# GpSimd adds eight scaled attention positions in four pairs, and TensorE projects five sums instead of nine positions

### What does this kernel compute?

```python
o = jnp.einsum('bhpq,bhqd->bhpd', attn, v)
o = o.transpose(0, 2, 1, 3).reshape(B * NW, P, C)     # P = 9 positions
o = o @ w_proj.T + b_proj
o = _layernorm(o, ln2_g, ln2_b)
po = o.reshape(B, NW, P, C).transpose(0, 3, 2, 1).reshape(B, C, P, Ho, Wo)
for i in range(K):
    for j in range(K):
        out = out.at[:, :, i:i + Ho, j:j + Wo].add(po[:, :, idx])
...
x = x + conv(...); t = t + ffn(...)                    # top-2 of 8 experts
x = x + conv2(...); t = t + scan over 4096 steps       # layer 1
```

### What was edited?

After its last power of a round GpSimd adds the scaled tiles 0 and 1, 2 and 3, 4 and 5, 6 and 7, in place, each pair as soon as both are scaled. TensorE projects the four sums and the ninth tile. The first pair is projected in slot 3, the second in slot 5, the third in slot 7, and the ninth tile and the fourth pair in slot 8. TensorE's wait for each scaled tile falls away, apart from those in the last slots.

```diff
+            def pair_sums(i):
+                for p in range(WINS // 2):
+                    pl.wait_ge(S["u_ready"], i * WINS + 2 * p + 2)
+                    pl.tensor_tensor(win9[:, 2 * p, :], win9[:, 2 * p, :], win9[:, 2 * p + 1, :], ALU.add)\
+                        .then_inc(S["pair_ready"], 1)
...
                 if back:
                     pl.wait_ge(S["lnB_bc"], j + 1)
                     power("lnC", rs[:], var[:], j)
+                if main:
+                    pair_sums(i)
...
+            def pair_proj(i, p):
+                pe.wait_ge(S["pair_ready"], i * (WINS // 2) + p + 1)
+                return pe.matmul(psF, wproj_g[:], win9[:, 2 * p, :], start=p == 0, stop=p == 3)
...
                         if main:
                             if n == 0:
                                 pe.wait_ge(S["vary_ready"], 3 * i + 3)
-                            pe.wait_ge(S["u_ready"], i * WINS + n + 1)
                             if n + 3 < WINS:
                                 rs_spread(i, n + 3, front)
                         if front and n == WINS - 2:
                             pe.wait_ge(S["eT_ready"], 4 * m + 2)
+                            if main:
+                                pe.wait_ge(S["u_ready"], i * WINS + WINS - 1)
                             e_spread(0, 1)
                             e_spread(1, 1)
                         if front and n == WINS - 1:
+                            if main:
+                                pe.wait_ge(S["u_ready"], (i + 1) * WINS)
                             e_spread(2, 1)
                         if main:
-                            mm = pe.matmul(psF, wproj_g[:], win[:, n // KW, n % KW, :], start=n == 0, stop=n == WINS - 1)
+                            if n in (3, 5, 7):
+                                pair_proj(i, n // 2 - 1)
                             if n == WINS - 1:
-                                mm.then_inc(S["final_mm"], 1)
+                                pe.wait_ge(S["u_ready"], (i + 1) * WINS)
+                                pe.matmul(psF, wproj_g[:], win9[:, WINS - 1, :], start=False, stop=False)
+                                pair_proj(i, 3).then_inc(S["final_mm"], 1)
```

More of the change, by code:

```diff
@@ L196, in program @@
             r_spread win_ready proj_mm sqy_ready vary_mm var_row var_turned vary_ready rsy_ready rsv_ready rc_ready cnt_ready
-            rc_turned rcT_ready rs_spread u_ready final_mm x1_ready
+            rc_turned rcT_ready rs_spread u_ready pair_ready final_mm x1_ready
             lnA_mean lnA_cent lnA_sq lnA_var lnA_v lnA_rs
```

### Where does the old version spend its time?

How to read it: one execution, slowest core, us unless ns; L and a number is a source line. 1 busy time by engine, 2 the same in 40 slices (tenths; PEclk the granted TensorE clock), 3 DMA queues, 4 the chain that set the end, 5 groups by cost and what they waited for, 6 DMA issues and landing times.

```text
span 7992.6 us, 170010 instructions
## 1 busy us (share of the span) xinstructions
PE 7175.3 (90%) x61196; PEld 3601.6 (45%) x61901; DVE 4747.1 (59%) x8044; ACT 2344.5 (29%) x6594; POOL 3579.4 (45%) x2669
## 2 busy tenths in 40 slices
PE   6899999998999899899899989899899999999998
PEld 3444444444444444444444444444444444444444
DVE  5888888888888888888888888888400000000000
ACT  1222222322222232222223222222233333333333
POOL 4665666566566656666665666566200000000000
PEclk8999999999999999999999999999899999999999
DMA  0000000000000000000000000000000000000000
GB/s 14 13 12 18 12 12 12 18 12 12 17 13 12 12 18 12 12 17 13 12 12 18 12 12 17 13 12 12 19 21 24 24 21 21 24 24 21 24 24 18
DMA packets 149313, 128.85 MB, mean 16 GB/s; under 512 B 16024, under 2 KB 116512, under 8 KB 149280
## 3 DMA queue, kind: packets, MB, share of 16 engines
q1 hardware_dynamic: 149280, 128.43, 5.2%
HBM read 78.07 MB, written 50.33 MB: 16 GB/s over the span
## 4 chain that ended last, share of the span: by engine, by line
issue 37%; PE 29%; DVE 17%; POOL 13%; DMA 2%; DVEq 0%; POOLq 0%; ACT 0%; SPq 0%; ACTq 0%
POOL prod_p L497 7%; PE ps L559 6%; POOL rsy L545 5%; PE ps L780 4%; PE ps L731 4%; PE ps L852 3%; DVE prod_d L1110 2%; DMA out<-hs 2%; PE ps L617 1%; DVE win L1226 1%; POOL hs L364 1%; PE ps L565 1%; DVE win L1354 1%; PE ps L600 1%; PE ps L606 1%
## 5 line engine op out<-in xcount | busy, mean ns | idle before, releaser
L497 POOL TENSOR_TENSOR prod_p<-q,k_pad 128x512 f32<-128x512 f32 x768 | 1172.0, 1559 | 484.1 <-DVE win L1230 474.5
L294 DVE TENSOR_SCALAR ps<-hs,tiny 128x256 f32<-128x256 f32 x128 | 93.7, 733 | 2117.4 <-ACT hs L348 2113.9
L336 PE MATMUL ps<-spread,ident_b 128*128 128x512 bf16 x3415 | 1327.5, 390 | 0.2 <-issue 0.2
L328 PE MATMUL ps<-hs,v_rec 128*32 128x8 f32 x32768 | 1017.9, 186 | 211.6 <-ACT hs L348 208.9
L348 ACT ACTIVATE hs<-ps 128x8 f32<-128x8 f32 x4096 | 728.3, 178 | 1518.4 <-PE ps L328 1518.4
L328 PEld LDWEIGHTS ps<-hs,v_rec 128*32 128x32 f32 x32768 | 644.8, 108 | 1115.3 <-ACT hs L348 1114.9
L364 POOL TENSOR_TENSOR hs<-hs 128x256 f32<-128x256 f32 x128 | 109.6, 856 | 2136.6 <-ACT hs L348 2136.6
L1345 DVE TENSOR_TENSOR ev<-ps,v_pad 128x512 f32<-128x512 f32 x1280 | 848.1, 685 | 83.0 <-PE ps L731 78.7
L731 PE MATMUL ps<-eT,spread 120*128 120x512 bf16 x2048 | 673.4, 413 | 125.5 <-DVE win L1345 105.8
L507 POOL TENSOR_TENSOR hs_a<-ev 128x512 f32<-128x512 f32 x192 | 244.0, 1271 | 863.3 <-DVE ev L1345 863.3
L545 POOL TENSOR_TENSOR rsy<-vary,minus_half 128x16 f32<-128x16 f32 (+1 forms) x192 | 433.3, 2269 | 426.8 <-DVE vary L1180 426.8
(11 more groups left out here) (218 smaller groups left out, 11501.3 us busy)
## 6 DMA issues: line engine op xcount, KB each, us to landing
xh<-x_halo SPq DMA_DIRECT2D x64, 384.0 KB, 3.3
xres<-x_halo SPq DMA_DIRECT2D x64, 256.0 KB, 3.4
xb_scratch<-xb SPq DMA_DIRECT2D x64, 256.0 KB, 3.6
wx_scratch<-wx SPq DMA_DIRECT2D x64, 256.0 KB, 2.0
hs<-wx_scratch SPq DMA_DIRECT2D x32, 512.0 KB, 3.9
hs<-xb_scratch SPq DMA_DIRECT2D x32, 512.0 KB, 4.3
out<-hs SPq DMA_DIRECT2D x32, 512.0 KB, 5.0
ok<-valid SPq DMA_DIRECT2D x64, 20.0 KB, 1.7
```

The source lines that it names most:

```text
L328: m = pe.matmul(psZ[32 * g:32 * g + 32, h, IMGS * j:IMGS * (j + 1)], v_rec[:, 32 * g:32 * g + 32], prev, start=False, stop=True, skip_grou ...
L336: pe.matmul(ps[:, 7, :], ident_b[:], spread[:, 0:4, :], start=True, stop=True, skip_group_check=True)
L497: pl.tensor_tensor(rows(prod_p[:, n % POOL_RING, :]), rows(q[:]), head_shift(k_pad, SEQ[BY_POOL[n]]), ALU.mult).then_inc(S["prod_pool"], 1)
```

### What were the times without the change?

| | |
|---|---|
| time, median of 3 runs | 7989.44 us (7980.4 to 7993.47) |
| profiled execution, its own time | 7994.31 us |
| its span in the profile | 7992.6 us |
| busy PE, DVE, ACT, POOL | 7175.3, 4747.1, 2344.5, 3579.4 us |
| L852 (the projections) | x1152, 589.0 us busy, mean 593 ns |
| mean granted TensorE clock | 0.978 |

### What was predicted before the run?

TensorE's chain from the softmax transposes to x1 was taken to bound the closing stage: 1.8 us later, 0.86 saved, so 0.9 to 1.0 us a round, times 63 about 60 us, giving 8050 us, range 8015 to 8115.

### Did it help?

Change in run time: +2.9%.

The changed kernel takes 8218.26 us (median of 4, 8215.64 to 8226.2) against 7988.11 before: 230 us more, a ratio of 1.0288 with a 95% interval of 1.0273 to 1.0302. The forecast had the sign, but 62 us in place of 230. The profiled execution took 8226.2 us, with a span of 8224.5 and a mean granted clock of 0.945 in place of 0.978.

What follows compares the result with a forecast made beforehand.

Steps and rivals of the forecast that it cites:

- the sign: Whole kernel: the change makes it slower, chance 0.80; 0.13 for faster by over 0.2%, 0.07 for within 0.2%.
- a cost that might come on top: Closing stage and after: TensorE idles some 3 us, so a longer clock dip could add up to a microsecond a round.
- the projections ahead of the transposes had slack: Closing stage: the first four projections stood where TensorE had slack, so taking them away gives nothing.
- the wait for the first sum delays the transposes by 1.8 us, less 0.86 saved: Closing stage: transposes wait for GpSimd's first sum, one later projection is saved; x1 comes 0.9 to 1.0 us later a round.
- The later sums: Closing stage: GpSimd's three further sums follow at 1.28 us each, ready when TensorE comes, the last by a small margin.
- The strongest way to the other side: Closing stage: first sum ready or transposes not holding; 1.72 us a round saved, about 7880 us; faster by over 0.2%: 0.13.

### Why was the prediction right in sign and wrong in size?

**The main cause of the outcome is TensorE's clock.** The change takes projections out of the closing stage of each round (from VectorE's product of the norm factors to x1), where they also kept TensorE busy, and it lets TensorE wait there for GpSimd's first sum. The clock, at 1.00 in this stage before, came to between 0.66 and 0.75 in the first two steps of 5 us of the rounds looked at, and the first projection and the transposes of the softmax parts, which are on the chain, took 4.11 us in place of 2.37. With the removed work made up and the wait filled by matmuls whose output nobody reads, GpSimd's sums unchanged, the kernel took 8062.21 us against 7985.28 before: +77 us in place of the change's +230. So 153 us, two thirds, hang on the clock.

*The step that failed: the clock, named as a cost that might come on top, at most a microsecond a round, and put at nothing in the sum.* The prediction expected it from TensorE's idling, about 3 us, and read its size from a stretch after x1. In the changed kernel such a stretch ran at 1.00; it was the stage itself that slowed. The low clock measured about 2.2 us a round there (18.41 us, and 16.23 with the work made up). The rest of the round differed by another 0.5 us (72.97 less 72.47); the clock does not explain that, as it was low there for 4.3 us a round, and for 5.9 with the work made up.

TensorE's idling is part of what lowers the clock, as the prediction had it. In 41 of 63 rounds of the changed kernel the clock was full when the first projection started behind the wait, and fell 0.1 to 1.3 us later. With the first sum made early, and the projections still missing, the clock was low for 0.15 us of a round from the transposes' start to x1, in place of 3.43.

*The step before it: the projections ahead of the transposes had slack, so taking them away gives nothing.* That held for their time and not for what else they did. With four of them left out of the kernel before and nothing added, it took 8114.56 us against 7985.28, and the clock fell in the stage in every round, with TensorE's pauses just before it at 0.25, 0.62 and 0.49 us. In 56 of 63 rounds that fall was over before the transposes and cost the stage nothing; most of the cost lay in the rest of the round, 73.59 us in place of 72.59.

The Trainium skill ("TensorE: Matmul & The Clock Gate", section "HAM oscillation — how this bites in real kernels") describes a loop in which each iteration's work starts at the low clock after a wait. The trace agrees that the fall returns in round after round, and in those 41 rounds it begins just behind the wait (2.58 us in the round read). But the clock also fell ahead of the wait, and it fell in the kernel without that wait too.

*The second step: the wait for the first sum delays the transposes by 1.8 us, less 0.86 saved.* Right. At full clock the transposes started 2.0 us later and x1 came 1.13 us later in a round, for a forecast of 0.9 to 1.0; 8062 us for a forecast of 8050. The later sums were ready in time, as forecast (in the round read the last one was there at 3103.39, its projection began at 3107.60). But the wait also set what the clock cost: it puts the first projection on the chain ahead of the transposes, and the clock is low over both. With the first sum made early, so that the wait is gone, the stage takes 16.88 us whether TensorE's missing work is made up or not (8084.93 and 8086.02 us for the kernel).

*What was not in the sum: GpSimd's additions stop VectorE.* VectorE's addition of the softmax denominators went from 0.45 to 1.49 us, ending with GpSimd's addition beside it. With the four additions put into the kernel before and used by nobody, it took 8060.32 us against 7979.28: 81 us. It adds nothing to the 77 as far as the stage shows: that grew by 1.13 us, which the later transposes less the saved projection give alone; the stall falls into the wait for the first sum. It does bound what better ordering can bring: with the first sum early and TensorE's work made up, 8084.93 us; with the additions then cut to 8 of 512 columns, 8010.19 against 7979.28.

*The strongest way to the other side, 7880 us if the sum were ready in time,* was mispriced: with the early sum the kernel took 8086.02 us, since the stalls and VectorE's chain to the last norm's product stand behind the wait. Even with the additions all but gone the stage was 0.33 us shorter, not 1.72.

Open: the change's low clock was repaired by work in the earlier slots and by work in the wait at once; which of the two would do alone was not tried, so whether the wait would lower the clock with all projections in place is not shown.

### What carries over to other kernels?

Work that TensorE does in slack was not free to remove here: look at the granted clock of the stage, and at what would be left to keep it up. Before an addition moves to GpSimd, look which VectorE instructions with two inputs in SBUF run beside it, and whether the chain passes through them; and price a new wait at the clock that will hold when it ends, not at the durations of before.

### What did the hardware show?

VectorE instructions with two SBUF inputs did not run beside a GpSimd addition: the addition of the softmax denominators (`dsum`) took 1.49 us in place of 0.45, the small product of the norm factors 1.23 in place of 0.19 when the first sum came early, each until about the end of the addition. VectorE's product with one input in PSUM, `ev`, took 0.685 us on average, with GpSimd at its column sums. It goes the other way too: the first of the three additions took 1.51 us of the chain, with a VectorE instruction of two SBUF inputs still running as it started, where a lone one takes 1.26. The Trainium skill ("SBUF — State Buffer", section "Who interferes with whom") has an exclusive lock, taken by whichever starts first, between a VectorE instruction with two SBUF inputs and a GpSimd instruction that reads SBUF. The trace agrees for the additions. Beside GpSimd's power of 128x4 elements (1.01 us) it shows no such wait: VectorE's 128x800 instruction `e`, with two SBUF inputs, took 0.98 us, as long as its like `es` with GpSimd idle.

TensorE's lower clock shows in single instructions: the 16 bf16 transposes took 1.91 us in the timeline of the changed kernel and 1.06 with the work made up by unread matmuls. And leaving work out made the whole slower: 129 us for four projections fewer in each round, nothing else changed.
